# Four cross-attention blocks on eight cores: offsets for each attention round in the planned order of jobs, and picks woven in pairs

### Which function is being tuned?

```python
# block 0: 16 heads of 8, causal self-attention joined with attention to the context, then an FFN
q, k_self, v_self = split(ln(x) @ w_qkv + b);  k_ctx, v_ctx = split(ctx @ w_ckv + b)
attn = softmax(where(mask, q @ concat(k_self, k_ctx).T / sqrt(8), -inf))
x = x + attn @ concat(v_self, v_ctx)
x = x + gelu(ln(ln(x)) @ w1 + b1) @ w2 + b2
# block 1: 16 heads, self-attention, cross-attention, gated FFN
x = attention(ln(x), ln(x), Wq1, Wkv1, Wo1, bo1) + x
x = attention(ln(x), ctx, Wq2, Wkv2, Wo2, bo2) + x
x = geglu_ff(ln(x), ...) + x
# block 2: one head, self-attention, cross-attention, two gelu layers, with layernorms
# block 3: one head, cross-attention to the context, plus the residual
```

### Which lines change?

The table AHEAD gets an entry for each of the 28 rounds where it had one for each of 7 passes, and all its numbers are new; so the order on every engine, the banks and the fillers' places are new. The walk has other constants: it doubles a TensorE job's cost before 8 us (fillers alone were thus counted, before 7 us), lets table switches of ScalarE compete at a price of 9.2 where the price was without bound, and has longer hops. Two sel jobs that follow one another with different row groups can be joined: TensorE waits for both, claims both banks and alternates their matmuls. The table of the picks ("sels") is cut in two jobs of VectorE, "sels" and "picks". Gaps before 8 us get fillers by another formula.

```diff
-TABLE_STAY = 1.537736602613047e+18
+TABLE_STAY = 9.2
...
-COLD_UNTIL = 7.0
-STAY = 8.2
+COLD_UNTIL = 8.0
+STAY = 6.6
...
 AHEAD = {
-    ("PV", 1, 0, 0): -7, ("PV", 1, 0, 1): -554, ("PV", 1, 1, None): -648, ("PV", 2, 0, None): -105,
...
+    ("PV", 10): 19, ("PV", 11): 4, ("PV", 13): -106, ("PV", 15): -25, ("PV", 17): -411, ("PV", 18): -42,
...
     if what in ("S", "nm", "ST", "PV", "acc", "out"):
-        return (what, *PASSES[job[1] // GROUPS])
+        return (what, job[1])
...
-SEM_HOP = 0.07
-PE_LATENCY = 0.15
+SEM_HOP = 0.085
+PE_LATENCY = 0.165
+
+WOVEN = 0.12
+WOVEN_WAIT = 0.25
...
-                add(("sel", *key, g), "R", [mm(n, 6, False)] + copy, [("mid", *key), ("sels",)])
+                add(("sel", *key, g), "R", [mm(n, 6, False)] + copy, [("mid", *key), ("picks",)])
...
-    add(("sels",), None, [("DVE", 2.0)], [])
+    add(("sels",), None, [("DVE", 1.1)], [])
+    add(("picks",), None, [("DVE", 1.3)], [("sels",)])
...
+    woven, pick = {}, None
...
-        del ready[(j, i)]
+        cost, there = stages[i][1], ready.pop((j, i))
+        if e == "PE":
+            if j[0] == "sel" and pick and pick[0][-1] != j[-1] and max(there, free[unit]) <= pick[1] + WOVEN_WAIT:
+                woven[pick[0]], cost, pick = j, WOVEN, None
+            else:
+                pick = (j, start) if j[0] == "sel" else None
+            if start < COLD_UNTIL:
+                cost *= 2
...
+                if j in woven.values():
+                    gap = 0.0
                 if gap > (FILLED_FROM if sum(r[1] for r in recent) > ACTIVE * STRETCH else FILLED_IF_IDLE):
-                    n = int(max(1.0, FILLED_SHARE * (gap - 0.1) / FILLER / (2 if start < COLD_UNTIL else 1)))
+                    n = int(gap / FILLER / 2 + 0.5) if start < COLD_UNTIL else int(max(1.0, FILLED_SHARE * (gap - 0.1) / FILLER))
...
-        clock[e] = start + stages[i][1]
+        clock[e] = start + cost
...
-        def pe_pick(pe, job):
-
-            key, g = job[1:-1], job[-1]
-            o = op_no[key]
-            n = S if key[0] == "kc" else HT
+        def pe_picks(pe, jobs):
+
+
             pe.wait_ge(picks_set, 1)
-            for ready in (lead_ready, mid_ready, parts_ready):
-                pe.wait_ge(ready[o], 1)
-            ps = claim(pe, job)
-            r = slice(KB * g, KB * g + KB)
+            for job in jobs:
+                for ready in (lead_ready, mid_ready, parts_ready):
+                    pe.wait_ge(ready[op_no[job[1:-1]]], 1)
+            into = [claim(pe, job) for job in jobs]
             for i in range(2):
                 for term in range(3):
-                    mm = pe.matmul(ps[:, i * n:(i + 1) * n], picks[r, 0 if key[0] == "q" else 1, term, i, :],
-                                   parts[r, o, term, 0:n], start=(term == 0), stop=(term == 2),
-                                   tile_position=(KB * g, 0))
-            mm.then_inc(fills(job), 1)
+                    for job, ps in zip(jobs, into):
+                        key, g = job[1:-1], job[-1]
+                        n = S if key[0] == "kc" else HT
+                        r = slice(KB * g, KB * g + KB)
+                        mm = pe.matmul(ps[:, i * n:(i + 1) * n], picks[r, 0 if key[0] == "q" else 1, term, i, :],
+                                       parts[r, op_no[key], term, 0:n], start=(term == 0), stop=(term == 2),
+                                       tile_position=(KB * g, 0))
+                        if i == 1 and term == 2:
+                            mm.then_inc(fills(job), 1)
...
             elif what == "sel":
-                pe_pick(pe, job)
+                if job not in WOVEN_WITH.values():
+                    pe_picks(pe, [job] + ([WOVEN_WITH[job]] if job in WOVEN_WITH else []))
...
+            elif what == "picks":
                 dve.wait_ge(picks_begun, 2)
```

More of the change, by code:

```diff
@@ L192 @@
 AHEAD = {
[4 rows of a table removed]
[L197 to L226, removed]
@@ L227 @@
-    ("turn", 9, 1): -13, ("v", 0, 0): 706, ("v", 0, 1): 17, ("v", 1, 1): 97, ("vc", 1): 7, ("vd", 3): 8,
-    ("vx", "c"): -559, ("vx", "d"): -2, ("wo", 1, 0): 32, ("wo", 1, 1): 6, ("wo", 2, 2): 21, ("wqT", "c"): -283,
[8 rows of a table added]
+    ("Sd", "d", 1): 1, ("acc", 0): -13, ("acc", 10): -8, ("acc", 16): 18, ("acc", 19): 16, ("acc", 2): 19,
+    ("acc", 24): 5, ("acc", 27): -17, ("acc", 3): 29, ("acc", 6): -48, ("acc", 7): -5, ("att", 1): -338,
+    ("att", 3): -405, ("bias", "b2", 2): 5, ("bias", "bff2", 0): 1, ("bias", "bff2", 1): 11, ("bias", "bff2", 2): 3,
@@ new lines @@
+    ("bias", "bo1", 1): -5, ("bias", "bo2", 0): 42, ("bias", "bo2", 1): -13, ("bias", "c", 1): -6,
+    ("bias", "m", 1): -3, ("colx",): 3, ("ffn", 0, 0): -4, ("ffn", 0, 2): 21, ("ffn", 0, 3): 2, ("ffn", 1, 0): -26,
+    ("ffn", 1, 1): 3, ("ffn", 1, 2): -38, ("ffn", 1, 3): -2, ("gate", 0): 10, ("gate", 1): -8, ("gate", 2): 1,
+    ("h1", 0): -4, ("h1", 1): -23, ("h2", 1): -41, ("hat", 0, 2): -3, ("hat", 0, 3): 91, ("hat", 1, 1): -3,
+    ("hat", 1, 2): -149, ("hat", 10, 0): 18, ("hat", 2, 0): 3, ("hat", 2, 2): 11, ("hat", 2, 3): -402,
@@ new lines @@
+    ("hat", 3, 0): -37, ("hat", 3, 1): -26, ("hat", 3, 2): 1, ("hat", 5, 0): -2, ("hat", 5, 2): -32,
+    ("hat", 5, 3): 115, ("hat", 6, 0): -4, ("hat", 7, 0): 39, ("hat", 8, 0): -2, ("hat", 9, 0): -10, ("hat", 9, 1): 6,
+    ("hid", 0): 151, ("hid", 1): 4, ("hid", 2): 4, ("hid", 3): -5, ("k", 0, 1): -3, ("k", 1, 0): 2, ("kc", 1): -232,
+    ("kd", 0): 8, ("kw", "c"): 14, ("kw", "d"): 5, ("kx", "d"): 19, ("lin", 1): -119, ("lin", 3): 18,
+    ("mid", "k", 0, 0): 11, ("mid", "kc", 0): 16, ("mid", "kc", 1): 10, ("mid", "q", 0, 1): -5,
@@ new lines @@
+    ("mid", "q", 2, 0): -3, ("mom", 0, 0): 20, ("mom", 1, 0): 12, ("mom", 1, 2): 5, ("mom", 2, 0): -19,
+    ("mom", 2, 1): 18, ("mom", 3, 2): 3, ("mom", 4, 0): 48, ("mom", 4, 1): 14, ("mom", 4, 2): -1, ("mom", 6, 1): -178,
+    ("mom", 7, 0): -1, ("mom", 7, 1): -40, ("mom", 8, 0): 7, ("mom", 8, 1): -4, ("mom", 9, 0): -3, ("mom", 9, 1): 40,
+    ("nm", 11): 20, ("nm", 12): 29, ("nm", 14): -18, ("nm", 16): -22, ("nm", 17): -1, ("nm", 19): -38, ("nm", 20): -5,
+    ("nm", 22): -18, ("nm", 26): -220, ("nm", 27): 19, ("nm", 3): 40, ("nm", 4): -7, ("nm", 5): -1, ("nm", 7): -1,
@@ new lines @@
+    ("nm", 8): 1, ("nma", 11): 16, ("nma", 8): -5, ("out", 0): 5, ("out", 1): 6, ("out", 10): -16, ("out", 11): 21,
+    ("out", 12): 6, ("out", 15): -3, ("out", 17): -195, ("out", 19): 76, ("out", 2): 17, ("out", 21): -3,
+    ("out", 22): -467, ("out", 23): 5, ("out", 24): -11, ("out", 25): 62, ("out", 3): 666, ("out", 5): -5,
+    ("out", 6): -20, ("out", 7): 4, ("out", 8): -37, ("out", 9): 224, ("own", 1): -4, ("picks",): -9,
+    ("pt", "c", 0): -16, ("pt", "m", 0): 12, ("pv", "d", 1): -8, ("pv", "m", 0): 16, ("pv", "m", 1): 7,
@@ new lines @@
+    ("q", 0, 0): 48, ("q", 0, 1): 28, ("q", 1, 1): 2, ("q", 2, 0): 14, ("q", 2, 1): 18, ("rstd", 0, 0): -2,
+    ("rstd", 1, 1): 4, ("rstd", 10, 1): -10, ("rstd", 2, 2): 5, ("rstd", 2, 3): -1, ("rstd", 4, 1): 11,
+    ("rstd", 4, 2): 33, ("rstd", 5, 2): 16, ("rstd", 5, 3): 7, ("rstd", 6, 1): -29, ("rstd", 7, 1): 50,
+    ("rstd", 8, 1): 3, ("rstd", 9, 1): 22, ("scale", 12): 48, ("scale", 13): -353, ("scale", 14): -178,
+    ("scale", 15): -444, ("scl", 1, 3): -5, ("scl", 10, 0): -6, ("scl", 7, 0): -7, ("scl", 8, 1): -353,
@@ new lines @@
+    ("sel", "k", 1, 0): -210, ("sel", "k", 1, 1): 8, ("sel", "q", 0, 0): -3, ("sel", "q", 1, 0): -117, ("split",): -1,
+    ("stk", "kc", 1): -8, ("stk", "q", 1, 1): 2, ("stk", "q", 2, 0): 5, ("turn", 0, 1): 4, ("turn", 0, 2): 6,
+    ("turn", 0, 3): 133, ("turn", 10, 0): -18, ("turn", 11, 0): -24, ("turn", 11, 1): -1, ("turn", 12, 0): 87,
+    ("turn", 12, 1): 19, ("turn", 12, 2): 84, ("turn", 2, 0): -61, ("turn", 2, 2): -17, ("turn", 3, 0): 2,
+    ("turn", 3, 1): 1, ("turn", 3, 2): -12, ("turn", 3, 3): -8, ("turn", 4, 0): 2, ("turn", 4, 1): 7,
@@ L229 @@
+    ("turn", 4, 3): -1, ("turn", 5, 0): 4, ("turn", 7, 1): -3, ("turn", 7, 2): 2, ("turn", 8, 0): -9,
+    ("turn", 9, 0): -14, ("turn", 9, 1): -46, ("v", 1, 0): 243, ("vx", "c"): 61, ("vx", "d"): -18, ("wo", 1, 0): -3,
+    ("wo", 1, 2): -2, ("wo", 2, 0): 4, ("wo", 2, 1): 3, ("wo", 2, 3): 29, ("wqT", "c"): -14, ("wqT", "d"): 29,
 }
@@ L556, in plan @@
     assert len(done) == len(jobs), "jobs that wait for one another"
-    return {e: order[e] for e in ENGINES}, banks, done, busy, fillers
+    return {e: order[e] for e in ENGINES}, banks, done, busy, (fillers, woven)
 def four_cross_attention_blocks(nc: bass.Bass, out: bass.AP, x_in, ctx_in, mask_in, rows_in, bc_in, weights_in):
-    ORDER, BANK_OF, _, _, FILLERS = plan()
+    ORDER, BANK_OF, _, _, (FILLERS, WOVEN_WITH) = plan()
     nth = {}
```

### What does the profiler show before the change?

How to read it: one execution, slowest core, us unless ns; L and a number is a source line. 1 busy time by engine, 2 the same in 40 slices (tenths; PEclk the granted TensorE clock), 3 DMA queues, 4 the chain that set the end, 5 groups by cost and what they waited for, 6 DMA issues and landing times.

```text
span 268.8 us, 6907 instructions; the slowest of 8 cores (265.8 to 268.8 us)
## 1 busy us (share of the span) xinstructions
PE 253.8 (94%) x2386; PEld 159.6 (59%) x2386; DVE 186.5 (69%) x523; ACT 162.6 (60%) x297; POOL 65.3 (24%) x182
## 2 busy tenths in 40 slices
PE   5999999999999998999899999999999999999986
PEld 2676676555565655665445444555455578867763
DVE  6468888889972489387589989836667455547652
ACT  3463666565668842656986768686767755441342
POOL 3166244102220204041133122102412311014220
PEclk9979999999999996699999999999999999999999
DMA  5592070000000110000210000400000000000000
GB/s 131 137 285 113 12 223 6 2 2 0 4 2 2 35 38 0 0 4 1 70 50 2 0 2 2 117 5 0 2 4 0 2 0 2 0 4 1 2 0 20
DMA packets 9895, 8.64 MB, mean 32 GB/s; under 512 B 2189, under 2 KB 9479, under 8 KB 9735
## 3 DMA queue, kind: packets, MB, share of 16 engines
q1 hardware_dynamic: 9239, 7.66, 10.0%
q10 hardware_dynamic: 624, 0.54, 0.7%
HBM read 6.26 MB, written 1.94 MB: 31 GB/s over the span
## 4 chain that ended last, share of the span: by engine, by line
PE 83%; DVE 7%; issue 3%; ACT 3%; POOL 1%; DMA 1%; ACTq 0%; DVEq 0%; POOLq 0%
PE psum L1020 13%; PE psum L990 12%; PE psum L953 7%; PE psum L917 6%; PE psum L1120 5%; PE psum L1041 4%; PE psum L1016 3%; PE psum L945 3%; PE psum L869 3%; PE psum L1160 3%; PE psum L1058 3%; PE psum L969 3%; PE psum L949 2%; DVE mx L1520 2%; PE psum L884 2%
## 5 line engine op out<-in xcount | busy, mean ns | idle before, releaser
L1520 DVE TENSOR_REDUCE mx<-psum 128x2 f32<-128x308 f32 (+5 forms) x176 | 95.0, 583 | 20.6 <-PE psum L945 7.4
L1354 ACT ACTIVATE E<-psum 128x1024 f32<-128x1024 f32 (+1 forms) x72 | 70.2, 976 | 33.6 <-PE psum L990 24.7
L990 PE MATMUL psum<-q_stack,k_stack 100*128 100x256 bf16 (+1 forms) x224 | 35.9, 271 | 0.0
L1020 PE MATMUL psum<-E,v_self 128*9 128x256 f32 (+1 forms) x448 | 33.5, 366 | 0.0
L953 PE MATMUL psum<-k_stack,q_stack 100*128 100x512 bf16 (+3 forms) x96 | 29.4, 332 | 0.9 <-DVE tm L1680 0.4
L1120 PE MATMUL psum<-identb 128*128 128x256 bf16 x169 | 28.2, 302 | 2.0 <-POOL nhalf L1851 2.0
L1807 POOL TENSOR_TENSOR rs<-mv,nhalf 128x1 f32<-128x1 f32 x34 | 18.9, 557 | 39.3 <-DVE mv L1480 39.0
L1825 POOL TENSOR_SCALAR nm<-mx 128x8 bf16<-128x8 f32 x28 | 6.8, 244 | 86.2 <-DVE mx L1520 62.8
L990 PEld LDWEIGHTS psum<-q_stack,k_stack 100*128 100x128 bf16 x224 | 21.1, 100 | 7.0 <-issue 2.3
L1120 PEld LDWEIGHTS psum<-identb 128*128 128x128 bf16 x169 | 18.2, 110 | 6.0 <-POOL nhalf L1851 1.9
L917 PE MATMUL psum<-parts,late 32*128 32x256 bf16 (+1 forms) x168 | 19.6, 289 | 0.9 <-ACT q_stack L1323 0.4
(11 more groups left out here) (218 smaller groups left out, 448.0 us busy)
## 6 DMA issues: line engine op xcount, KB each, us to landing
wset<-in_weights SPq DMA_DIRECT2D x1, 1664.0 KB, 15.3
q_stack<-q_scratch SPq DMA_DIRECT2D x6, 192.0 KB, 3.2
bc<-in_bc SPq DMA_DIRECT2D x1, 960.0 KB, 10.3
wset<-in_weights SPq DMA_DIRECT2D x1, 832.0 KB, 8.0
q_scratch<-parts SPq DMA_DIRECT2D x3, 192.0 KB, 2.0
q_scratch<-parts SPq DMA_DIRECT2D x3, 128.0 KB, 2.2
k_stack<-k_scratch SPq DMA_DIRECT2D x2, 192.0 KB, 3.2
x<-in_x SPq DMA_DIRECT2D x2, 128.0 KB, 3.8
```

Of the source, the lines that this page charges most:

```text
L990: mm = pe.matmul(ps[:, j * HT:j * HT + HT - q0], k, q, start=True, stop=not masked)
L1020: mm = pe.matmul(o, v, e[:, j, 0:HT - q0], start=first, stop=last, tile_position=(0, KB * j), skip_group_check=True)
L1354: r = act.activation(e[:, :, 0:m], ps.rearrange("p (j t) -> p j t", j=4)[:, :, 0:m], ACT.Exp)
L1520: dve.tensor_reduce(o, src, AX.X, ALU.max).then_inc(frees(job), 1)
```

### How long did it take before?

| | |
|---|---|
| time, median of 3 runs | 269.78 us (269.6 to 269.91) |
| profiled execution: its own time, and span of its slowest core | 270.65 us, 268.8 us |
| spans of the eight cores | 265.8 to 268.8 us |
| mean granted TensorE clock of a core, share of full speed | 0.967 to 0.981 |
| busy, share of the span: TensorE, VectorE, ScalarE, GpSimd | 94%, 69%, 60%, 24% |
| chain that ended last, by engine | TensorE 83%, VectorE 7%, issue 3%, ScalarE 3% |

### Faster or slower?

Run time went up by 0.97%.

The changed kernel takes 272.52 us (median of 4 runs, 271.84 to 273.04), the kernel before 269.85 us beside it: a ratio of 1.0097, 95% interval 1.0067 to 1.0127. It is slower, where I had forecast 264.3 us.

What follows compares the result with a forecast made beforehand. The prediction took TensorE to bound the kernel from the first attention round to about 245 us. From 269.8 us it took 3.5 for the picks and 2 for the clock: about 264.3 us, between 259.5 and 269.0.

Steps and rivals of the forecast that it cites:

- The picks: about ten pairs form, each saves 0.5 us, 3.5 us in all.: TensorE's 28 pick jobs: ten pairs alternating row groups save 5 us of stream, 3.5 us counted because PSUM copies limit some.
- The clock: 2 us back.: Half clock near 17 to 20.5 and 102.5 to 112.5 us costs about 6 us; new order and denser filling avoid 2.
- Denser filling of the first stretch helps.: Start of the kernel: denser filling, with an order found with the clock in view, avoids part of the half clock, 2 us together.
- TensorE bounds the kernel, so only its stream counts.: First attention round to about 245 us: TensorE is 94% busy; only shortening its stream or running it faster moves the end.
- The strongest way to the other side: Woven picks and waits on VectorE's maxima bring ten more microseconds of half clock, costing 5 us: 271 us; slower, chance 0.08.

Runs made afterwards that it cites:

- a kernel whose start was delayed by 2.9 us at round 1: New order up to the first transposed scores of round 0, the kernel before's order for all behind it: 273.41 us, ratio 1.011.

### Why was the prediction wrong?

The forecast was 264.3 us, faster with a chance of 0.86; the kernel went from 269.85 to 272.52 us, slower by 1.0% (0.7 to 1.3%).

**Main cause.** The new order of the later attention rounds is worse: it leaves TensorE, which bounds the kernel, more gaps, most of them filled with filler matmuls. The changed program with the whole old order took the time of before (270.21 us, ratio 0.9993, 0.9973 to 1.0014). With the old order to round 12 and the new one behind, it took 273.48 us (1.0121), as slow as the changed kernel. With the new order to round 8 and the old one behind, it took 270.47 us (1.0017). Most of the loss is made ahead of the last output of the attention: that comes 1.7 us later than before (medians of eight cores, 218.15 against 216.40 us), with the same TensorE work done in both orders (160.5 us by the plan's costs), and the tail adds 0.2.

What the new order does there was found by splitting each interval between TensorE's matmul starts in the traces, mean of eight cores, from the first exp of round 12 to the end, changed kernel against whole old order: 131.0 us against 128.6. Of the 2.4 us more, about 1.6 are filler matmuls (132 against 119), 0.3 changes between the full array and its parts, 0.6 work that the old order had done earlier, 0.2 the half clock, less 0.3 of plain waits. The split is an estimate: what lies over the usual interval of a matmul's own kind counts as a change or a wait. Most fillers stand in gaps that the plan saw coming, so fillers and waits together, 1.3 us, are in the main time in which TensorE had nothing to do; without seven of the new order's fillers the kernel took 272.27 us, not clearly less, and waits took the place of more than half of those that fell away behind round 12. Which neighbour of which job is wrong was not isolated.

The rest is on the slowest core. The median core lost 1.9 us, the time 2.7: in two of the four runs one core had a mean granted clock of 0.962, lower than any in 20 runs of the kernel before (0.967), and those two took 273.0 us, the other two 272.0. Why the new order brings such a core more often was not tested.

**"The picks: about ten pairs form, each saves 0.5 us, 3.5 us in all."** This failed twice. The number: the plan weaves a pair only where two jobs of different row groups follow one another within 0.25 us, and the new order has one such pair. I could not see the plan's answer in the profile, and should have priced the pairs from how the picks stood in the order before: mostly one by one, each behind its own copy. Weaving every neighbour of the old order in different row groups gave six pairs, not ten. The size: a woven pair does pass in the time of one job (12 matmuls in 0.83 us, a job's 6 in 0.82), but unwoven neighbours overlap already: 12 matmuls of two such jobs took 1.06 us in the kernel before. Three jobs that follow one another took 1.36 us unwoven and 1.19 with two of them woven, 0.17 us saved, and the wait for the copy behind them grew by 0.15. With six pairs woven in the old order the kernel took 274.46 us: the pairs at the start wait for both banks, 0.77 and 1.19 us, which is 1.9 us at the first exp and 2.3 at the end on the median core; the rest was a longer stretch at the half clock on one core.

**"The clock: 2 us back."** The mean granted clock of the eight cores was 0.975 before and 0.975 after in the traced runs, so the term came to nothing. The stretch of some ten microseconds at 0.50 near 100 to 112 us stands in both, on every core, for 10.2 or 6.8 us. Ahead of it both orders have the first scores of the self-attention, which wait 0.7 us at a time for VectorE's maxima; that part is the same in both. Whether these waits bring the fall was not tested.

**"Denser filling of the first stretch helps."** At first it did what it was for. Fillers passed at 0.11 us each by 8 to 9 us on all eight cores, where before they still took 0.21 us at 10 us on five of eight, and the first scores began at 14.8 us, not 17.2. But the clock still fell to half at 12.9 to 15.0 us on five cores. I had folded this into the clock's 2 us, and it came to nothing at the end. First, VectorE filled up: on the slowest cores it was busy for 7.55 of the 8 us from 12 to 20, where it had been 5.11. Second, of the 1.6 us lead at the first exp, 1.4 us is work put off: by the plan's own costs the new order has 9.8 us of TensorE work ahead of it, the old one 11.2. At round 4 both orders have 34.9 us of work done, and the changed kernel and the changed program with the whole old order are there at the same time, 54.4 us. With the new order to round 8 and the old one behind, the kernel took 1.0017 of the time before.

**"TensorE bounds the kernel, so only its stream counts."** Right, and it is why the loss is passed on: a kernel whose start was delayed by 2.9 us at round 1 ended 2.4 us late. The price I left out is the one this rule implies. A wholly new order is not free: each place where it leaves TensorE a gap, or makes it change the array's configuration, adds to the end. The plan charges 0.1 us for such a change, and the traces bear that out. Four matmuls of the weighted values, side by side in four column groups, are followed by the next four 0.22 us after their start and by a matmul on the full array after 0.33: 0.11 us for leaving. A full-array matmul (128 columns fp32, or 256 bf16) is followed by its like after 0.11 us and by one of the weighted values after 0.20: 0.09 us for entering. The Trainium skill, TensorEngine Tiling (Array Packing), Key Properties, says that a change of the tiling mode drains TensorE; these traces agree in that each change costs time, about 0.1 us. The new order has 176 such crossings to the old one's 172, with STAY, the plan's reluctance to change, lowered from 8.2 to 6.6.

**The strongest way to the other side** was given as 271 us by one more fall of the clock for ten microseconds. The side was right and the mechanism for the most part was not: in the mean of the cores, clock falls account for 0.2 us behind round 12, and time in which TensorE was not fed for the most. On the slowest core a little of it came true: a core at 0.962 made two of the four runs 1.0 us longer than the others.

### What carries over to other kernels?

Where a change replaces a whole schedule, price the schedule: take how far ahead or behind each milestone is, and how much of the bounding engine's work lies before it. A milestone reached sooner with less work done is no gain, and a step between two milestones is no loss of that stretch when work was moved across the first of them. Compare at places where both orders have done the same work. A new instruction pattern is worth its saving times the places where the schedule uses it, and only beyond the overlap that neighbours already have. When old and new orders are spliced to find a loss, look at the milestones on both sides of the cut, since the cut can make a gap of its own.

### What was not expected of the hardware?

Matmuls of two pick jobs in different 32-row groups overlap without being alternated in the program: three jobs, 18 matmuls, took 1.36 us, where one job's six take 0.82, and their starts come in twos some 20 ns apart. Two neighbouring jobs, 12 matmuls, took 1.06 us. A change between the full array and its column groups costs about 0.1 us, one way and the other. And the profile's granted clock reads 1.00 for the slowest core's stretch from 10 to 12 us before, while the fillers there take 0.24 us each on average, twice what they take later: in the first microseconds the durations tell more than the clock's row.
